# A weighted mean over 12,500 buckets: a ring of three slots of seven chunks in place of four slots of six

### What is the reference?

```python
# r_inputs: (512, 12500) f32, uniform in 0..1; embeddings: (12500, 64) f32
out = jnp.matmul(inputs, embeddings)
s = jnp.sum(inputs, axis=-1, keepdims=True)
out = jnp.where(s > 0, out / s, jnp.zeros_like(out))
```

### Which lines change?

The ring gets three slots of seven chunks and goes four rounds. There are no opening blocks: slot 0 is filled by two transfers, of 2 and 5 chunks, at first, and its readers wait for both. The 84 left-over buckets are loaded in one transfer behind the ring and go through `products` and the GpSimd sum; then come blocks of 4, 2 and 2, and five chunks by row, the last loaded in two halves. The order of the by-row part is otherwise kept. In seven chunks VectorE adds five, in four two. TensorE waits once, at the start, for all that is prepared.

```diff
@@ constants
-OPENING = [2, 4]
-CHUNKS = 6
-SLOTS = 4
-ROUNDS = 3
-SHRINKING = [5, 4, 2, 2, 1]
+CHUNKS = 7
+SLOTS = 3
+ROUNDS = 4
+FIRST_PIECES = [2, 5]
+SHRINKING = [4, 2, 2]
 TAIL = 5
+TURN_AHEAD_OF = 1
+LANES_AHEAD_OF = 3
-VECTOR_CHUNKS = {6: 4, 5: 4, 4: 3, 2: 2, 1: 1}
+VECTOR_CHUNKS = {7: 5, 4: 2, 2: 2}
+PREPARATIONS = 4
+def landed(slot, round):
+
+    return (round + (len(FIRST_PIECES) if slot == 0 else 1)) * 16
...
@@ sync engine (issues the loads)
-            for i, n in enumerate(OPENING):
-                first = FIRST_OPENING[i]
-                sp.dma_start(head[:, first:first + n, :], rows_of(first * P, n)).then_inc(opening_loaded[i], 16)
-            for s in range(SLOTS):
-                sp.dma_start(ring[:, s], rows_of(HEAD + s * CHUNKS * P, CHUNKS)).then_inc(slot_loaded[s], 16)
+            for i, n in enumerate(FIRST_PIECES):
+                first = sum(FIRST_PIECES[:i])
+                sp.dma_start(ring[:, 0, first:first + n], rows_of(first * P, n)).then_inc(slot_loaded[0], 16)
+            for s in range(1, SLOTS):
+                sp.dma_start(ring[:, s], rows_of(s * CHUNKS * P, CHUNKS)).then_inc(slot_loaded[s], 16)
...
+            sp.dma_start(rest[0:REST, :], packed[TAIL_END:BUCKETS, :]).then_inc(rest_loaded, 16)
             for i, n in enumerate(SHRINKING):
...
-            for c in range(TAIL):
+            for c in range(TAIL - 1):
                 at = SHRINKING_END + c * P
                 sp.dma_start(tail[:, c, 1:], packed[at:at + P, :]).then_inc(tail_loaded[c], 16)
+            at = TAIL_END - P
             cut = DIM + TILE_ROWS
-            sp.dma_start(rest[0:REST, 1:1 + cut], packed[TAIL_END:BUCKETS, 0:cut]).then_inc(rest_loaded[0], 16)
-            sp.dma_start(rest[0:REST, 1 + cut:], packed[TAIL_END:BUCKETS, cut:]).then_inc(rest_loaded[1], 16)
+            sp.dma_start(tail[:, TAIL - 1, 1:1 + cut], packed[at:at + P, 0:cut]).then_inc(last_loaded[0], 16)
+            sp.dma_start(tail[:, TAIL - 1, 1 + cut:], packed[at:at + P, cut:]).then_inc(last_loaded[1], 16)
...
@@ TensorE
-            pe.wait_ge(products_cleared, 1)
-            for i, n in enumerate(OPENING):
-                pe.wait_ge(opening_loaded[i], 16)
-                for c in range(FIRST_OPENING[i], FIRST_OPENING[i] + n):
-                    multiply(head[:, c, :], c % TILES)
+            pe.wait_ge(prepared, PREPARATIONS)
             with pe.Fori(0, ROUNDS) as r:
                 for s in range(SLOTS):
-                    pe.wait_ge(slot_loaded[s], (r + 1) * 16)
+                    pe.wait_ge(slot_loaded[s], landed(s, r))
                     for c in range(CHUNKS):
-                        mm = multiply(ring[:, s, c, :], c % TILES)
+                        mm = multiply(ring[:, s, c, :], (s * CHUNKS + c) % TILES)
                     mm.then_inc(slot_used[s], 1)
+            pe.wait_ge(rest_loaded, 16)
+            multiply(rest[0:REST, :], (SLOTS * CHUNKS) % TILES)
             for i, n in enumerate(SHRINKING):
...
-            add_tail(0, 1)
-            pe.wait_ge(identity_step, 1 + TILES)
+            for c in range(TAIL - 1):
+                if c == TURN_AHEAD_OF:
+                    add_turned()
+                if c == LANES_AHEAD_OF:
+                    add_lanes()
+                pe.wait_ge(tail_loaded[c], 16)
+                for half in range(TILES):
+                    add_by_row(half, tail[:, c, 1 + DIM:], tail[:, c, 0:1 + DIM])
             for half in range(TILES):
-                pe.wait_ge(products_copied, 1 + half)
-                add_by_row(half, turned_in, identity[:, :], first=1)
-            add_tail(1, 3)
-            pe.wait_ge(lanes_summed, 2)
-            for half in range(TILES):
-                add_by_row(half, lane_sum, tail[:, 0, 0:1])
-            add_tail(3, TAIL)
-            for half in range(TILES):
-                pe.wait_ge(rest_loaded[half], 16)
-                add_by_row(half, rest[0:REST, 1 + DIM:], rest[0:REST, 0:1 + DIM]).then_inc(half_done, 1)
+                pe.wait_ge(last_loaded[half], 16)
+                add_by_row(half, tail[:, TAIL - 1, 1 + DIM:],
+                           tail[:, TAIL - 1, 0:1 + DIM]).then_inc(half_done, 1)
...
@@ GpSimd, behind its ring loop
+            pool.wait_ge(rest_loaded, 16)
+            nc.gpsimd.tensor_tensor(pool_acc[0:REST, :], rest[0:REST, DIM:], pool_acc[0:REST, :],
+                                    ALU.add).then_inc(pool_added, 1)
+            pool.wait_ge(pool_added, adds)
```

More of the change, by code:

```diff
@@ L18 @@
 TILE_GROUPS = GROUPS // TILES
-OPENING = [2, 4]
-FIRST_OPENING = [sum(OPENING[:i]) for i in range(len(OPENING))]
-CHUNKS = 6
-SLOTS = 4
-ROUNDS = 3
-SHRINKING = [5, 4, 2, 2, 1]
+CHUNKS = 7
[3 more added lines that the diff above has]
+SHRINKING = [4, 2, 2]
 FIRST_SHRUNK = [sum(SHRINKING[:i]) for i in range(len(SHRINKING))]
 TAIL = 5
-HEAD = sum(OPENING) * P
-RING_END = HEAD + ROUNDS * SLOTS * CHUNKS * P
+TURN_AHEAD_OF = 1
+LANES_AHEAD_OF = 3
+RING_END = ROUNDS * SLOTS * CHUNKS * P
 SHRINKING_END = RING_END + sum(SHRINKING) * P
@@ L33 @@
 REST = BUCKETS - TAIL_END
-assert 0 < REST <= P and GROUPS == TILES * TILE_GROUPS
+assert 0 < REST <= P and GROUPS == TILES * TILE_GROUPS and sum(FIRST_PIECES) == CHUNKS
 LANES = 2
-VECTOR_CHUNKS = {6: 4, 5: 4, 4: 3, 2: 2, 1: 1}
+VECTOR_CHUNKS = {7: 5, 4: 2, 2: 2}
 READERS = 3
+PREPARATIONS = 4
 def pairs(size):
@@ L45, in pairs @@
     return [(first, min(first + LANES, mine)) for first in range(0, mine, LANES)]
-OPENING_PAIRS = sum(len(pairs(n)) for n in OPENING)
-OPENING_POOL = sum(n - VECTOR_CHUNKS[n] for n in OPENING)
+def landed(slot, round):
+    return (round + (len(FIRST_PIECES) if slot == 0 else 1)) * 16
 RING_PAIRS = len(pairs(CHUNKS))
 RING_POOL = CHUNKS - VECTOR_CHUNKS[CHUNKS]
-POOL_ADDS = OPENING_POOL + ROUNDS * SLOTS * RING_POOL + sum(n - VECTOR_CHUNKS[n] for n in SHRINKING)
+POOL_ADDS = ROUNDS * SLOTS * RING_POOL + 1 + sum(n - VECTOR_CHUNKS[n] for n in SHRINKING)
 def weighted_mean_kernel(nc, packed, out):
@@ L69, in sem @@
             return ctx.enter_context(nc.semaphore(name))
-        head = sb("head", [P, sum(OPENING), WIDTH])
         ring = sb("ring", [P, SLOTS, CHUNKS, WIDTH])
@@ L74, in weighted_mean_kernel @@
         tail = sb("tail", [P, TAIL, 1 + WIDTH])
-        rest = sb("rest", [P, 1 + WIDTH])
+        rest = sb("rest", [P, WIDTH])
         identity = sb("identity", [P, DIM])
@@ L88, in weighted_mean_kernel @@
         groups = by_row[:, :, 0:TILE_GROUPS * (DIM + 1)].rearrange("p t (h w) -> p t h w", w=DIM + 1)
-        opening_loaded = [sem(f"opening_loaded{i}") for i in range(len(OPENING))]
         slot_loaded = [sem(f"slot_loaded{s}") for s in range(SLOTS)]
         shrinking_loaded = [sem(f"shrinking_loaded{i}") for i in range(len(SHRINKING))]
-        tail_loaded = [sem(f"tail_loaded{c}") for c in range(TAIL)]
-        rest_loaded = [sem(f"rest_loaded{half}") for half in range(TILES)]
+        rest_loaded = sem("rest_loaded")
+        tail_loaded = [sem(f"tail_loaded{c}") for c in range(TAIL - 1)]
+        last_loaded = [sem(f"last_loaded{half}") for half in range(TILES)]
         slot_used = [sem(f"slot_used{s}") for s in range(SLOTS)]
-        products_cleared = sem("products_cleared")
-        by_row_cleared = sem("by_row_cleared")
+        prepared = sem("prepared")
         sums_cleared = sem("sums_cleared")
@@ L103, in weighted_mean_kernel @@
         identity_step = sem("identity_step")
-        ones_set = sem("ones_set")
         scale_cleared = sem("scale_cleared")
@@ L134, in _ @@
                     sp.dma_start(ring[:, s],
-                                 rows_of((r * SLOTS + s) * (CHUNKS * P) + HEAD, CHUNKS)).then_inc(slot_loaded[s], 16)
+                                 rows_of((r * SLOTS + s) * (CHUNKS * P), CHUNKS)).then_inc(slot_loaded[s], 16)
+            sp.dma_start(rest[0:REST, :], packed[TAIL_END:BUCKETS, :]).then_inc(rest_loaded, 16)
             for i, n in enumerate(SHRINKING):
@@ L165, in add_by_row, with add_turned, add_lanes @@
                 return mm
-            def add_tail(first, last):
-                for c in range(first, last):
-                    pe.wait_ge(tail_loaded[c], 16)
-                    for half in range(TILES):
-                        add_by_row(half, tail[:, c, 1 + DIM:], tail[:, c, 0:1 + DIM])
-            pe.wait_ge(products_cleared, 1)
-            for i, n in enumerate(OPENING):
-                pe.wait_ge(opening_loaded[i], 16)
-                for c in range(FIRST_OPENING[i], FIRST_OPENING[i] + n):
-                    multiply(head[:, c, :], c % TILES)
+            def add_turned():
+                for half in range(TILES):
+                    pe.wait_ge(products_copied, 1 + half)
+                    add_by_row(half, turned_in, identity[:, :], first=1)
+            def add_lanes():
+                pe.wait_ge(lanes_summed, 2)
+                for half in range(TILES):
+                    add_by_row(half, lane_sum, tail[:, 0, 0:1])
+            pe.wait_ge(prepared, PREPARATIONS)
```

(56 more changed lines are left out.)

### What did one profiled run look like?

The page is one execution under the profiler, slowest core; times in us unless marked ns, Lnnn a source line. Parts: engine busy times, 40 slices in busy tenths (PEclk is TensorE's granted clock), DMA queues, the critical chain, the costliest instruction groups (busy, mean ns, idle before and its releaser), DMA issues.

```text
span 75.2 us, 912 instructions
## 1 busy us (share of the span) xinstructions
PE 51.5 (68%) x312; PEld 16.6 (22%) x312; DVE 44.2 (59%) x46; ACT 2.5 (3%) x5; POOL 35.9 (48%) x38
## 2 busy tenths in 40 slices
PE   0066979877593929395775939293957799999930
PEld 0011203130211213030312112130302132238920
DVE  4462709275573919193755739191937588999150
ACT  6000000000000000000000000000000000003020
POOL 6102409376583919294765839292846663300000
PEclk9999999999999999999999999999999999999997
DMA  1999999999999999999999999999999999999402
GB/s 22 355 421 429 441 419 434 419 441 434 419 441 426 426 441 419 426 441 419 419 426 434 426 426 419 441 426 412 448 408 429 408 424 399 396 392 391 124 0 70
DMA packets 3941, 28.95 MB, mean 385 GB/s; under 512 B 444, under 2 KB 868, under 8 KB 2020
## 3 DMA queue, kind: packets, MB, share of 16 engines
q1 hardware_dynamic: 3796, 28.87, 92.4%
q10 hardware_dynamic: 144, 0.07, 0.3%
HBM read 28.80 MB, written 0.13 MB: 385 GB/s over the span
## 4 chain that ended last, share of the span: by engine, by line
DMA 73%; PE 15%; SPq 5%; issue 2%; DVE 1%; DVEq 0%
DMA ring<-packed_dram 45%; DMA shrinking<-packed_dram 28%; PE products L154 10%; PE by_row L162 5%; SPq L130 2%; SPq L138 2%; SPq L128 1%; SPq L134 1%; DVE scale L254 0%; DVE result L263 0%; DVE positive L246 0%; DVE inverse L248 0%; SPq L131 0%; DVEq L253 0%; DVEq L245 0%
## 5 line engine op out<-in xcount | busy, mean ns | idle before, releaser
L154 PE MATMUL products<-ring 128*64 128x512 f32 x144 | 34.3, 612 | 14.6 <-DMA ring<-packed_dram 14.6
L209 DVE TENSOR_TENSOR lane_acc<-ring,lane_acc 128x1024 f32<-128x1024 f32 x24 | 29.5, 1229 | 20.8 <-DMA ring<-packed_dram 20.4
L283 POOL TENSOR_TENSOR pool_acc<-ring,pool_acc 128x512 f32<-128x512 f32 x24 | 30.6, 1277 | 20.5 <-DMA ring<-packed_dram 19.6
L154 PEld LDWEIGHTS products<-ring 128*64 128x64 f32 x144 | 9.4, 139 | 40.3 <-DMA ring<-packed_dram 26.0
L154 PE MATMUL products<-head 128*64 128x512 f32 x12 | 5.7, 1076 | 5.1 <-DMA head<-packed_dram 5.1
L209 DVE TENSOR_TENSOR lane_acc<-shrinking,lane_acc 128x1024 f32<-128x1024 f32 (+1 forms) x7 | 7.5, 1076 | 1.5 <-DMA shrinking<-packed_dram 1.4
L154 PE MATMUL products<-shrinking 128*64 128x512 f32 x28 | 7.5, 603 | 0.7 <-DMA shrinking<-packed_dram 0.7
L209 DVE TENSOR_TENSOR lane_acc<-head,lane_acc 128x1024 f32<-128x1024 f32 (+1 forms) x3 | 3.2, 1051 | 3.1 <-DMA head<-packed_dram 3.1
L283 POOL TENSOR_TENSOR pool_acc<-shrinking,pool_acc 128x512 f32<-128x512 f32 x2 | 2.6, 1277 | 2.4 <-DMA shrinking<-packed_dram 2.4
L283 POOL TENSOR_TENSOR pool_acc<-head,pool_acc 128x512 f32<-128x512 f32 x1 | 1.3, 1270 | 4.9 <-DMA head<-packed_dram 4.9
L154 PEld LDWEIGHTS products<-shrinking 128*64 128x64 f32 x28 | 2.0, 135 | 6.3 <-DMA shrinking<-packed_dram 4.3
(11 more groups left out here) (20 smaller groups left out, 6.5 us busy)
## 6 DMA issues: line engine op xcount, KB each, us to landing
ring<-packed_dram SPq DMA_DIRECT2D x12, 1728.0 KB, 13.5
shrinking<-packed_dram SPq DMA_DIRECT2D x1, 1440.0 KB, 16.5
tail<-packed_dram SPq DMA_DIRECT2D x5, 288.0 KB, 21.3
head<-packed_dram SPq DMA_DIRECT2D x1, 1152.0 KB, 5.8
shrinking<-packed_dram SPq DMA_DIRECT2D x1, 1152.0 KB, 18.9
shrinking<-packed_dram SPq DMA_DIRECT2D x2, 576.0 KB, 20.3
head<-packed_dram SPq DMA_DIRECT2D x1, 576.0 KB, 3.5
shrinking<-packed_dram SPq DMA_DIRECT2D x1, 288.0 KB, 21.1
```

The costliest lines, as they stand in the source:

```text
L154: return nc.tensor.matmul(products[DIM * tile:DIM * (tile + 1), :], chunk[:, 0:DIM], chunk[:, DIM:], start=False, stop=False, skip_group_c ...
L209: nc.vector.tensor_tensor(lane_acc[:, 0:lanes, :], chunks, lane_acc[:, 0:lanes, :], ALU.add).then_inc(vector_added, 1)
L283: nc.gpsimd.tensor_tensor(pool_acc[:, :], chunk, pool_acc[:, :], ALU.add).then_inc(pool_added, 1)
```

### How long did it take before?

| what | value |
|---|---|
| time, median of 3 runs | 77.37 us (77.2 to 78.09) |
| the profiled execution: its time, its span | 77.25 us, 75.2 us |
| TensorE (PE) busy | 51.5 us, 68% |
| VectorE (DVE) busy | 44.2 us, 59% |
| GpSimd (POOL) busy | 35.9 us, 48% |
| load queue's packets, share of 16 engines' span | 92.4% |
| DRAM read over the span | 385 GB/s |
| chain that ended last: transfers, PE | 73%, 15% |
| first transfer (2 chunks): issue to landing | 3.5 us |
| ring transfer (6 chunks): issue to landing | 13.5 us |

### What was predicted before the run?

Transfers set the pace until the last left-over bucket blocks, TensorE the end; +0.2 + 0.5 - 0.55 gave about +0.15 us, forecast as no change: 77.6 us, range 77.0 to 78.6.

### What happened to the run time?

The edit saved 0.52% of the run time.

The kernel takes 76.88 us (median of 20 executions, 76.78 to 77.55) against 77.34 us before (20 executions, 77.19 to 78.09): ratio 0.9948, interval 0.9935 to 0.9961.

The account below looks back on a forecast made before the run.

Parts of the forecast that it names:

- one more chunk in the last bucket block: TensorE at the last bucket block: two chunks instead of one, 2.79/6 = 0.47 us more.
- the sum inside the span: End of the kernel: +0.2 (last bucket block later) + 0.5 (its extra chunk) - 0.55 (by-row group gone), about +0.15 us.
- The rhythm of the ring: Ring transfers: a seven-chunk block every 4.83 us, against 4.15 for six chunks; the ring ends at 60.85 us.
- three slots were expected to suffice: Ring: slot 0 free near 14.2 us, successor due at 22.2, needing 4.83 plus about 2 us; one microsecond to spare.
- The feared dry queue: Ring: TensorE stays at its opening pace, slots come free late, queue runs dry; about 79 us; slower by over 1% 0.24.
- The short block: Transfers behind the ring: 84 left-over rows add about 0.5 us (84/128 of 0.75); last bucket block near 67.0 us, 0.2 later.
- The group of sixteen matmuls that is gone: TensorE behind the last bucket block: one group fewer, 0.55 us saved, since the short block is no longer by row.

### Why was the prediction wrong?

The forecast was 77.6 us and no change; measured were 76.88 against 77.34 us, 0.46 us less. Two steps failed. One was never stated: the prediction added up the changes inside the span, from the first to the last instruction, and put the sum on top of the median time. So it put the change of the 2 us outside the span at nothing, without a reason; it was -0.2 us. The other is a term of the sum: 0.47 us for one more chunk in the last bucket block, which cost nothing. With it the sum inside the span came to +0.15 us, where -0.15 was measured in the mean.

The largest part of the gain, and its main cause, lies outside the span. About 0.2 us of the 0.46 fell there, because VectorE's program became shorter: the opening blocks and two of the blocks behind the ring had their own VectorE code, and without it (54 built instructions instead of 63) a packet of 8 KB of instructions that the kernel before fetched behind its end, at 77.0 us, is not fetched. With nine idle instructions put back on VectorE, and nothing else, the packet was there again and the time outside the span went back to 2.03 us; the kernel before has 2.01 to 2.04, the changed one 1.81. TensorE's program at nearly its old length (1.80), eight more semaphores on a longer sync program (1.86) and GpSimd's program at its old length (1.77) did not do it. Without these 0.2 us the kernel would have taken about 77.1 us, just within the stated range. Another 0.15 us or so were gained inside the span (75.12 against 75.27 us in the mean), and about 0.1 us is not placed, as the spans before come from other executions than the median of 77.34 us.

On fetches the Trainium skill ("Runtime: NRT & Kernel Launch", Instruction fetch mechanics) says that crossing a 16 KiB boundary costs one bump of a DMA queue's tail and is "mostly hidden". Where a 16 KB packet came at the end of the data, at 70.55 us in the changed kernel, the trace agrees: TensorE's chain has no gap there (68.94 to 71.79 us). The 8 KB packet behind the end goes with 0.2 us; whether it is such a crossing is not shown.

Step by step:

- The rhythm of the ring was right. A seven-chunk block was put at 4.83 us and came every 4.81; three slots were expected to suffice with a microsecond to spare, and the refill of the first slot, issued at 14.45 us, landed at 22.29 (forecast 22.2). The feared dry queue did not come.
- The short block was mis-sized. Moving the 84 left-over rows ahead of the last blocks was priced at 0.5 us by their bytes. In the profiled execution, 3.49 us passed from the last ring block (61.01) to the landing of the four-chunk block (64.50), where four chunks alone took 2.79 before (60.37 to 63.16); with the 0.18 us by which the last ring block itself was late this makes 0.88 us, and the rate fell to 346 GB/s there. The size varies: against the ring cut alone, where the last bucket block was taken at 66.56 us, it came 0.82 us later in this execution (67.38) and 0.57 to 0.69 us later in three profiles of the changed kernel with only idle instructions added (67.13 to 67.25). The move alone, in the old cut, put the last bucket block 0.91 us later and made the kernel 0.26 us slower (77.56 against 77.30 us).
- The extra chunk of the last bucket block was priced at 0.47 us of TensorE and cost nothing, the largest miss among the terms of the sum. From taking the last block to the end of the products it took 1.08 us with two chunks (67.39 to 68.47) and 1.09 with one (66.78 to 67.87): before, TensorE was still at the block of two that had come at 66.03. By luck this error and the one of the short block cancel in part: the end of the products was forecast 0.7 us later, and came 0.60 us later in this execution and 0.34 to 0.47 in the three others.
- The group of sixteen matmuls that is gone was priced at 0.55 us, the busy time of its weight loads; the by-row part got 0.65 to 0.66 us shorter in all four profiles. So the sum inside the span, +0.15 us by the prediction, was -0.06 in the profiled execution, -0.19 to -0.31 in the three others and -0.15 in the mean of spans. In these profiles the gain inside the span is that the by-row part got shorter by more than the products came later.
- The sum of 0.15 us on top of the median of 77.37 us gives 77.5; the 77.6 that was stated has 0.1 us more, for which no term is given.

Of the two halves of the change, the ring cut alone took 76.97 us, most of the gain. The move of the left-over rows loses 0.26 us in the old cut and costs nothing in the new one, since there TensorE is still busy with the long block: the last bucket block comes 0.82 us later, the products only 0.48, and a by-row group is saved. The 0.09 us between 76.97 and 76.88 show nothing: the changed kernel with eight idle semaphores, run beside the ring cut alone, took 76.96.

Left open: what decides at which point of a program a packet of instructions is fetched, and whether the 0.2 us are the wait for that packet itself; shown is that they come and go together, with VectorE's instructions alone. In all three kernels that have it the packet comes 1.7 to 1.8 us behind the end of the span, and the kernels without it have 1.77 to 1.86 us outside in all, which would fit a fetch that delays the end.

### What carries over to other kernels?

Take the time less the span of both kernels first: where it differs, part of the outcome is not in the traced work, and a view of the transfers behind the end can show an instruction packet that the other kernel lacks. In a kernel bound by transfers that ends in a chain on one engine, price a small block moved forward by what such a transfer costs there, not by its bytes alone (here 0.57 to 0.91 us against 0.5), and look whether the engine behind it is waiting (then the delay counts in full) or still busy (then part of it is hidden). Before pricing a last block by its size, look whether the engine has caught up with the blocks before it: here one chunk and two took the same 1.1 us from the taking of the block to the end of the products.

### What did the runs show of the hardware?

- An 8 KB packet of instructions, fetched 1.7 to 1.8 us behind the end of the span, went with 0.2 us of time that no traced instruction accounts for; nine instructions on VectorE decided on it (2.03 us outside with them, 1.81 without).
- A 16 KB packet of instructions is fetched once near the end in each of the eight traces, and holds one transfer engine for about 1 us. With TensorE's ring loop written out it came at 65 to 67 us, among the data, instead of at 70 to 72, the bucket block in transfer landed 1.30 us later, data trickled on at some 25 GB/s until 71.85 us instead of ending at 70.65, and the kernel was 1.27 us slower than the changed one (78.15 against 76.88). The trace fits one engine held up by the packet; that the packet is the cause was not tried by itself.
- A transfer of 84 rows ahead of others delayed the last bucket block by 0.57 to 0.91 us, where a whole chunk of 128 rows takes 0.75 between landings; what makes it vary was not found.
